# An RWKV block on one core: v kept in PSUM, f2*v on VectorE, decay factors from relu and exp on ScalarE

**Trace summary.** The page is one execution under the profiler, slowest core; times in us unless marked ns, Lnnn a source line. Parts: engine busy times, 40 slices in busy tenths (PEclk is TensorE's granted clock), DMA queues, the critical chain, the costliest instruction groups (busy, mean ns, idle before and its releaser), DMA issues.

```text
span 162.8 us, 1927 instructions
## 1 busy us (share of the span) xinstructions
PE 136.2 (84%) x521; PEld 92.8 (57%) x521; DVE 139.3 (86%) x311; ACT 93.1 (57%) x184; POOL 95.3 (59%) x97
## 2 busy tenths in 40 slices
PE   6999997699883698599596639999992799999981
PEld 6964443273550363264262639986781678888871
DVE  3688999999999999999999999849989436888773
ACT  3348779494771791873836541789661346644750
POOL 2005078969383573655689599599939953300760
PEclk9999999999999789869999975999999569999999
DMA  4980000000000000000000000000000000000066
GB/s 122 363 322 0 2 0 0 4 2 0 0 0 0 0 0 2 0 2 0 0 4 0 0 0 0 0 4 0 2 2 0 0 0 0 0 4 0 0 258 258
DMA packets 2890, 5.50 MB, mean 34 GB/s; under 512 B 448, under 2 KB 448, under 8 KB 2880
## 3 DMA queue, kind: packets, MB, share of 16 engines
q1 hardware_dynamic: 2880, 5.38, 9.1%
HBM read 3.28 MB, written 2.10 MB: 33 GB/s over the span
## 4 chain that ended last, share of the span: by engine, by line
DVE 37%; PE 30%; issue 15%; POOL 13%; ACT 2%; DVEq 1%; POOLq 0%
PE bank L873 6%; POOL xn L264 6%; DVE bb L598 6%; DVE num L617 6%; PE bank L869 5%; PE bank L870 5%; DVE aa L608 5%; DVE st L534 4%; POOL h_lo L252 4%; DVE er L590 4%; PE bank L765 3%; DVE f L584 3%; DVE pp L576 2%; PE bank L845 2%; DVE mv L538 2%
## 5 line engine op out<-in xcount | busy, mean ns | idle before, releaser
L796 PE MATMUL bank<-hh,w_now 128*128 128x512 f32 x48 | 26.6, 637 | 0.0
L797 PE MATMUL bank<-hh,w_prev 128*128 128x512 f32 x48 | 25.7, 617 | 0.0
L213 POOL TENSOR_TENSOR f<-pp 128x512 f32<-128x512 f32 x8 | 10.9, 1367 | 24.0 <-DVE pp L576 23.8
L264 POOL TENSOR_SCALAR xn<-xs,nm,rs 128x128 f32<-128x128 f32 x32 | 23.1, 735 | 2.5 <-DVE rs L697 2.5
L860 PEld LDWEIGHTS bank<-wo_gT,num 128*128 128x128 f32 x64 | 16.0, 326 | 7.3 <-POOL num L243 4.3
L229 POOL TENSOR_TENSOR num<-num,aa 128x512 f32<-128x512 f32 x7 | 11.0, 1569 | 15.7 <-DVE aa L608 15.7
L818 PE MATMUL bank<-pp,minus_ident 128*128 128x512 f32 x16 | 9.5, 676 | 11.6 <-DVE f L584 11.5
L860 PE MATMUL bank<-wo_gT,num 128*128 128x128 f32 x64 | 15.7, 393 | 4.1 <-POOL num L243 4.1
L797 PEld LDWEIGHTS bank<-hh,w_prev 128*128 128x128 f32 x48 | 9.7, 201 | 12.6 <-issue 12.6
L252 POOL TENSOR_TENSOR h_lo<-h,h_hi 128x512 fp32r<-128x512 f32 x8 | 11.4, 1420 | 9.1 <-ACT h L380 9.1
L534 DVE BATCH_NORM_STATS2 st<-xs 128x6 f32<-128x128 f32 x64 | 13.7, 274 | 0.7 <-DMA xs<-x 0.7
(11 more groups left out here) (121 smaller groups left out, 336.3 us busy)
## 6 DMA issues: line engine op xcount, KB each, us to landing
xs<-x SPq DMA_DIRECT2D x8, 256.0 KB, 5.6
out<-xs SPq DMA_DIRECT2D x8, 256.0 KB, 2.0
w_ffn<-ffn_w SPq DMA_DIRECT2D x1, 512.0 KB, 5.3
w_att<-att_w SPq DMA_DIRECT2D x1, 384.0 KB, 3.8
w_att<-att_w SPq DMA_DIRECT2D x1, 256.0 KB, 4.2
cols<-small SPq DMA_DIRECT2D x1, 7.0 KB, 1.6
```

Source lines behind the costliest of these rows:

```text
L264: last = g.tensor_scalar(xn2[:, k, j * C:(j + 1) * C], xs[:, c, j * C:(j + 1) * C], nm2[:, c, j:j + 1], rs2[:, c, j:j + 1], ALU.add, ALU.mult)
L796: t_.matmul(bank[:, :], w_now[:, n, :], hh[:, m, o + 1:o + 1 + NT], start=True, stop=False)
L797: t_.matmul(bank[:, :], w_prev[:, n, :], hh[:, m, o:o + NT], start=False, stop=True).then_inc(S[done], 1)
```

**Old kernel.**

| what | value |
|---|---|
| median of 3 runs | 164.33 us (163.35 to 164.59) |
| span of the profiled execution (it has no time of its own beside the three runs) | 162.8 us |
| busy share of the span: PE, VectorE, ScalarE, GpSimd | 84%, 86%, 57%, 59% |
| 56 to 69 us, busy of 13 us: PE, VectorE, ScalarE, GpSimd | 10.38, 12.90, 7.55, 7.09 us |
| chain of waits by engine: VectorE, TensorE, issue, GpSimd, ScalarE | 37%, 30%, 15%, 13%, 2% |
| subtraction d1 on GpSimd (L213), f2*v on GpSimd (L222), mean of 8 | 1367 ns, 1453 ns |
| copy of v to SBUF on ScalarE (L321), mean in 55 to 83 us | 568 ns |

**Computes.**

```python
# w = -exp(w_decay); k, v, r: projections of h and of the token before it
q  = maximum(p, u + k_t);  e1 = exp(p - q);      e2 = exp(u + k_t - q)
y  = (e1 * a + e2 * v_t) / (e1 * b + e2)
q2 = maximum(p + w, k_t);  f1 = exp(p + w - q2); f2 = exp(k_t - q2)
a, b, p = f1 * a + f2 * v_t, f1 * b + f2, q2
# attention out = (sigmoid(r) * y) @ Wo;  x = x + ga * out
```

**Modification.** The ScalarE copy of v is dropped; f2*v and the weighting read v from PSUM, from two banks in turn. f2*v moves from GpSimd to VectorE. Both subtractions are dropped: once minus_p has left k minus the earlier p in PSUM (call it x), ScalarE computes relu(x + exp(decay)) and relu(w - x) and the exp of minus each, f1 and f2. minus_p now waits for the scan of p and no longer for d2. The stage orders and leads of all four engines are new. The last weighting moves into the pipeline. The diff, its core:

```diff
@@ -123,8 +123,9 @@
 
         banks = [ctx.enter_context(nc.psum_tensor(f"bank{i}", [P, NT], F32)) for i in range(8)]
 
-        T1_PS, K_PS, V_PS, R_PS, WO_PS, T2_PS = banks[0], banks[1:3], banks[3], banks[4], banks[5], banks[6:8]
-        MOD_PS, WOG_PS = banks[6], banks[7]
+        T1_PS, K_PS, R_PS, WO_PS, T2_PS = banks[0], banks[1:3], banks[4], banks[5], banks[6:8]
+        V_PS = [banks[7], banks[3]]
+        MOD_PS, WOG_PS = banks[6], banks[6]
 
         G_PS = [banks[1:4], [banks[0], banks[4], banks[5]]]
         UOC_PS, OT_PS = banks[1], banks[6:8]
@@ -205,22 +206,6 @@
                 for k in range(2):
                     g.memset(tile[:, k, 0:1], 0.0).then_inc(S["edges_set"], 1)
 
-            def d1(c):
-
-                k, (m, o) = c % RING, at(c)
-                after(pool, "p_ready", c)
-                after(pool, "a_ready", c, RING)
-                g.tensor_tensor(f1[:, k, :], pp[:, m, o:o + NT], pp[:, m, o + 1:o + 1 + NT],
-                                ALU.subtract).then_inc(S["d1_ready"], 1)
-
-            def f2v_(c):
-
-                k = c % RING
-                after(pool, "f2_ready", c)
-                after(pool, "v_ready", c)
-                after(pool, "a_ready", c, RING)
-                g.tensor_tensor(f2v[:, k, :], f2[:, k, :], vs[:, k, :], ALU.mult).then_inc(S["f2v_ready"], 1)
-
             def num_(c):
 
                 k, (m, o) = c % RING, at(c)
@@ -242,7 +227,7 @@
                 after(pool, "rg_ready", c)
                 g.tensor_tensor(num[:, k, :], num[:, k, :], den[:, k, :], ALU.mult).then_inc(S["y_ready"], 1)
 
-            pipeline((y, -4), (d1, -2), (logs, -3), (num_, -3), (f2v_, -2),
+            pipeline((logs, -3), (y, -4), (num_, -3),
                      ends=dict(num_=N - 1, logs=N - 1, y=N - 1))
 
             def h2_low(c):
@@ -283,7 +268,7 @@
             a.preload_act_table_set("natural_log_exp_and_others")
             act.wait_ge(S["small_in"], 16)
             a.activation(silu_e[:], cols[:, COND:COND + B], ACT.Exp, scale=-1.0).then_inc(S["silu_exp"], 1)
-            a.activation(w_col[:], col(DECAY), ACT.Exp).then_inc(S["decay_exp"], 1)
+            a.activation(w_abs[:], col(DECAY), ACT.Exp).then_inc(S["decay_exp"], 1)
             act.wait_ge(S["eps_set"], 1)
 
             def rstd1(c):
@@ -313,24 +298,44 @@
                              T1_PS[:, :].rearrange("q (j p) -> q p j", j=J), ACT.Identity,
                              scale=mod(CA, c // CPB), bias=mod(SA, c // CPB)).then_inc(S["h_ready"], 1)
 
-            def evac_v(c):
-                k = c % RING
-                after(act, "v_done", c)
-                after(act, "wv_ready", c, RING)
-                after(act, "f2v_ready", c, RING)
-                a.copy(vs[:, k, :], V_PS[:, :]).then_inc(S["v_ready"], 1)
-
             def exp_r(c):
                 k = c % RING
                 after(act, "r_done", c)
                 after(act, "logs_ready", c, RING)
                 a.activation(er[:, k, :], R_PS[:, :], ACT.Exp, scale=-1.0).then_inc(S["er_ready"], 1)
 
+            def rise(c):
+
+                k = c % RING
+                after(act, "minus_p_done", c)
+                after(act, "a_ready", c, RING)
+                after(act, "b_ready", c, RING)
+                if c == 0:
+                    act.wait_ge(S["decay_exp"], 1)
+                a.activation(f1[:, k, :], K_PS[c % 2][:, :], ACT.Relu, bias=w_abs[:, 0:1]).then_inc(S["rise_ready"], 1)
+
+            def exp_f1(c):
+
+                k = c % RING
+                after(act, "rise_ready", c)
+                a.activation(f1[:, k, :], f1[:, k, :], ACT.Exp, scale=-1.0).then_inc(S["f1_ready"], 1)
+
+            def fall(c):
+
+                k = c % RING
+                after(act, "minus_p_done", c)
+                after(act, "a_ready", c, RING)
+                after(act, "b_ready", c, RING)
+                if c == 0:
+                    act.wait_ge(S["w_ready"], 1)
+                a.activation(f2[:, k, :], K_PS[c % 2][:, :], ACT.Relu, scale=-1.0,
+                             bias=w_col[:, 0:1]).then_inc(S["fall_ready"], 1)
+
             def exp_f2(c):
 
                 k = c % RING
-                after(act, "d2_ready", c)
-                a.activation(f2[:, k, :], f2[:, k, :], ACT.Exp).then_inc(S["f2_ready"], 1)
+                after(act, "fall_ready", c)
+                a.activation(f2[:, k, :], f2[:, k, :], ACT.Exp, scale=-1.0).then_inc(S["f2_ready"], 1)
 
             def exp_e(c):
@@ -339,14 +344,6 @@
                 after(act, "den_ready", c, RING)
                 after(act, "wv_ready", c, RING)
                 a.activation(ev[:, k, :], K_PS[c % 2][:, :], ACT.Exp, bias=col(FIRST)).then_inc(S["e_ready"], 1)
-
-            def exp_f1(c):
-
-                k = c % RING
-                after(act, "d1_ready", c)
-                if c == 0:
-                    act.wait_ge(S["w_ready"], 1)
-                a.activation(f1[:, k, :], f1[:, k, :], ACT.Exp, bias=w_col[:, 0:1]).then_inc(S["f1_ready"], 1)
 
             def ln_r(c):
                 k = c % RING
@@ -388,8 +385,8 @@
                 after(act, "lnvar2", c)
                 a.activation(rs2[:, c, :], lv2[:, c, :], ACT.Exp, scale=-0.5).then_inc(S["rstd2_ready"], 1)
 
-            pipeline((exp_f1, -2), (rstd1, 0), (exp_r, -2), (exp_rg, -3), (exp_e, -2), (norm1, 0), (ln_r, -2),
-                     (ln_den, -2), (rstd2, -6), (evac_v, -1), (evac_h, 0), (exp_f2, -1),
+            pipeline((exp_f1, -2), (exp_r, -2), (rstd2, -7), (rstd1, 0), (norm1, 0), (ln_r, -2), (ln_den, -2),
+                     (evac_h, 0), (exp_rg, -2), (fall, -1), (rise, -1), (exp_f2, -1), (exp_e, -1),
                      ends=dict(rstd2=N // 2))
@@ -460,7 +457,7 @@
                 v.tensor_scalar(one_minus[:], cols[:, MIXK:MIXR + 1], -1.0, 1.0, ALU.mult,
                                 ALU.add).then_inc(S["mix_ready"], 1)
                 dve.wait_ge(S["decay_exp"], 1)
-                v.tensor_scalar(w_col[:], w_col[:], -1.0, None, ALU.mult).then_inc(S["w_ready"], 1)
+                v.tensor_scalar(w_col[:], w_abs[:], -1.0, None, ALU.mult).then_inc(S["w_ready"], 1)
                 dve.wait_ge(S["w_ready"], 1)
                 dve.wait_ge(S["eps_set"], 2)
                 v.tensor_scalar(w_full[:], w_full[:], w_col[:, 0:1], None, ALU.add).then_inc(S["w_ready"], 1)
@@ -566,7 +563,6 @@
                     dve.wait_ge(S["w_ready"], 2)
                     dve.wait_ge(S["edges_set"], 6)
                 after(dve, "p_ready", c, 1)
-                after(dve, "d1_ready", c, 2 * CPB)
                 after(dve, "minus_p_done", c, 2 * CPB)
                 if c % CPB == 0:
@@ -576,13 +572,13 @@
                 v.tensor_tensor_scan(pp[:, m, o + 1:o + 1 + NT], w_full[:], K_PS[k][:, :], pp[:, m, o:o + 1],
                                      ALU.add, ALU.max).then_inc(S["p_ready"], 1)
 
-            def d2(c):
-
-                k, (m, o) = c % RING, at(c)
-                after(dve, "p_ready", c)
-                after(dve, "f2v_ready", c, RING)
-                v.tensor_tensor(f2[:, k, :], K_PS[c % 2][:, :], pp[:, m, o + 1:o + 1 + NT],
-                                ALU.subtract).then_inc(S["d2_ready"], 1)
+            def f2v_(c):
+
+                k = c % RING
+                after(dve, "f2_ready", c)
+                after(dve, "v_done", c)
+                after(dve, "a_ready", c, RING)
+                v.tensor_tensor(f2v[:, k, :], f2[:, k, :], V_PS[c % 2][:, :], ALU.mult).then_inc(S["f2v_ready"], 1)
 
             def cap_r(c):
                 k = c % RING
@@ -612,9 +608,9 @@
 
                 k = c % RING
                 after(dve, "e_ready", c)
-                after(dve, "v_ready", c)
+                after(dve, "v_done", c)
                 after(dve, "wo_done", c, RING)
-                v.scalar_tensor_tensor(out=num[:, k, :], in0=ev[:, k, :], scalar=CAP, in1=vs[:, k, :],
+                v.scalar_tensor_tensor(out=num[:, k, :], in0=ev[:, k, :], scalar=CAP, in1=V_PS[c % 2][:, :],
                                        op0=ALU.min, op1=ALU.mult).then_inc(S["wv_ready"], 1)
 
             def den_(c):
@@ -657,15 +653,14 @@
                 after(dve, "rg_ready", N - 1)
                 v.tensor_tensor(num[:, k, :], num[:, k, :], den[:, k, :], ALU.mult).then_inc(S["last_y"], 1)
 
-            pipeline((stats1, 0), (scan_a, -3), (stats2, -5), (minus_mean1, 0), (scan_b, -2), (cap_r, -2), (run_max,
-                     -1), (den_, -2), (residual, -4), (d2, -1), (weigh_v, -2),
-                     ends=dict(scan_a=N - 1, scan_b=N - 1, cap_r=N - 1, den_=N - 1, weigh_v=N - 1, residual=5, stats2=4))
+            pipeline((stats1, 0), (f2v_, -2), (scan_b, -2), (minus_mean1, 0), (cap_r, -2), (den_, -2),
+                     (run_max, -1), (weigh_v, -2), (scan_a, -2), (stats2, -6), (residual, -4),
+                     ends=dict(scan_a=N - 1, scan_b=N - 1, cap_r=N - 1, den_=N - 1, residual=5, stats2=4))
 
             scan_b(N - 1)
             cap_r(N - 1)
```

(26 more changed lines are left out.)

**After the run.** Run time went down by 5.9%.

The changed kernel takes 154.54 us (median of 4 runs, 152.87 to 154.86) against 164.04 us (163.35 to 164.59, 4 runs) before: ratio 0.941, 95% interval 0.937 to 0.946. The profiled execution has a span of 153.1 us and took 154.86 us.

A forecast was written before the change was run, and what follows sets the result against it. VectorE was taken to set the pace between about 40 and 90 us. Four or five crowded chunks 2 us shorter gave 8 to 10 us, the tail about 1; 164.3 less 9.5 is 154.8, predicted 155.0, range 150.0 to 161.5.

The forecast's parts named there:

- The mechanism: VectorE, about 40 to 90 us: no gain by instruction count; waiting inside its instructions beside GpSimd shrinks, up to 3.1 us per chunk.
- The price of f2*v on VectorE: VectorE, each chunk: f2*v, one operand in PSUM, costs the same 0.68 us as the subtraction that goes.
- The saving per instruction: VectorE, per chunk: scan of b and cap lose 1.10 us each, weighting 0.88; up to 3.1 of 12.8 us.
- chunks of about 10.8 us, 2 us less, for the four or five chunks that are crowded: Crowded chunks, about 40 to 90 us: not all 3.1 us arrives, given ScalarE's load; 8 to 10 us in total.
- 9 of the remaining 9.7 us: ScalarE, per crowded chunk: works this long after two relu passes replace one copy, net about 0.6 us more, and waits in order.
- the first three may gain nothing: First three chunks: possibly no saving from the change, as they are already short.
- already near 10 us: First three chunks: their assumed length before the change, the reason they may gain nothing.
- strongest counter-case: Serial path scan, minus_p, relu, exp, scan sets a 13 us period in all eight chunks: 167 us; slower given 0.07.
- The tail: End of the chunk pipeline: GpSimd's f2*v of the last chunk goes, about 1 us; kernel's second half untouched.

**Why the prediction was right, and which of its steps missed.**

**What was predicted and measured.** The prediction was 155.0 us, from a gain of 8 to 10 us. Measured were 154.5 us against 164.0.

**The mechanism: right, and shown.** The prediction said that VectorE gains nothing by instruction count, and that its instructions get shorter because fewer of them overlap a GpSimd instruction. VectorE's busy time fell from 139.3 to 122.4 us with 311 instructions in both kernels. The main cause of the outcome is this: several of VectorE's instructions (the scan of b, the cap on the exponential of r, the weighting with v, in two chunks the denominator) were held up while a GpSimd instruction ran beside them. These groups got shorter by 17.6 us and the scan of a longer by 1.0, which is 16.6 of the 16.9 us. With one useless GpSimd product put back beside the scan of b, that scan took 2.39 us instead of 1.29, and the kernel 163.1 us instead of 154.5; each interval between two scans of p grew by what was held up in it, to 0.02 us. The Trainium skill, page "SBUF — State Buffer", section "Who interferes with whom", says: "A DVE instruction with two SBUF inputs contends with a GpSimd instruction that reads SBUF". The traces agree: the scan with both inputs in SBUF took 2.37 us beside GpSimd before the change and 1.29 alone after it, and the weighting with v in PSUM took 0.67 us beside a GpSimd instruction.

**The price of f2*v on VectorE: right.** It was put at the 0.68 us of the subtraction that goes, and took 682 ns.

**The saving per instruction: right in size, for three chunks.** The sum had 1.10 us for the scan of b, 1.10 for the cap and 0.88 for the weighting, 3.1 us a chunk. In the three crowded chunks, those of 12.1 to 13.9 us, they measured 1.08, 1.00 and 0.89 us. The cap was 0.1 us too large, since its short length was taken as the 0.32 us of a row in the chain of waits, which leaves out its overlap with the scan ahead of it; on the timeline it is 0.40. In the other chunks the scan of b had next to nothing to lose (1.25 to 1.41 us before). What was left out is that the scan of a, moved up a place in the order, now meets GpSimd: it takes 1.40 us on average instead of 1.27, and GpSimd's product beside it 2.2 us.

**The step that failed: "chunks of about 10.8 us, 2 us less, for the four or five chunks that are crowded".** There were three such intervals. They went from 13.9, 12.8 and 12.1 us to 11.0, 9.6 and 9.1 us, 3.0 us less each and 9.0 us in sum. The 10.8 us left 1.1 us of each chunk's saving to ScalarE. That was about right on average: VectorE idled 2.0, 0.8 and 0 us more in the three, 0.9 us on average. What the step did not have is other work that left these intervals: 1.23 us of the second norm's statistics in each of the first two, which the new order takes later, and in the first a denominator that had been held up (1.67 to 0.69 us). So that each interval shrank by about the 3.1 us of the three instructions is luck. The load put on ScalarE, "9 of the remaining 9.7 us", was too high as well: its recorded durations add up to 8.7 to 9.3 us for such an interval, but it was busy 8.9, 7.6 and 7.2 us, since the records overlap (one relu is recorded from 53.22 to 53.91 us, and the next pass starts at 53.80).

**The second step that failed: "the first three may gain nothing".** They were called "already near 10 us", and took 7.0, 9.6 and 8.3 us. The first interval between scans of p grew from 7.0 to 9.1 us. There the serial path shows that the prediction named as its strongest counter-case, the way from the scan of p over TensorE and ScalarE's factors to the next scan. The first f2*v waited 1.86 us for ScalarE's f2, and the first scan of b began at 17.56 us instead of 16.29. In the same interval the denominator now stands ahead of the next scan of p, another 0.69 us. The same path held two later intervals: VectorE idled 2.2 us in the fourth, and 2.1 us in the last, which took 9.7 us instead of 9.5 although VectorE's work in it fell by 1.9 us. It never came to the 13 us and the loss in every chunk that the counter-case had.

**The tail: too small.** About 1 us was expected, for the f2*v that GpSimd no longer has ahead of its last product (1.45 us), and 2.4 us came, although 2.5 us of statistics were moved there. VectorE's cap, denominator and two weightings behind the last scan of p also lost 3.3 us of hold-up, which the prediction did not count. Which of these set the 2.4 us was not tested. So one part was taken too small (1 instead of 2.4 us), one too optimistically (0 instead of plus 2.1), and one was spread over too many chunks with too little in each. That they cancelled to 0.5 us is luck.

**Where the rest of VectorE's 16.9 us went.** The time fell by 9.5 us. VectorE now idles 8.3 us ahead of f2*v and the scan of b until ScalarE has the factors. With those made earlier by ScalarE's order alone, the waits fell by 1.9 us and the eight scans of p came closer by 1.9 us, but the kernel took 154.3 us, within the noise of 154.5: the second half did not finish sooner. That these waits can be turned into time at the end was therefore not shown.

**The share of the parts.** With v copied and f2*v on GpSimd again the kernel took 160.2 us; with the two subtractions again, the one on GpSimd ahead of its other work, 158.7 us; with the orders of before 160.2 us. So none of the three parts carries the gain alone. The first and the third lengthen VectorE's instructions by way of GpSimd (8.7 us more with v copied, 6.6 us with the old orders), but they change its waits too: with the old orders it waited 7.3 us for ScalarE's part of the first norm, all of it in the first three intervals between scans of p, where 4.5 of the 5.8 us lost between these scans arose. With the second taken back, VectorE has 5.5 us of subtraction more and 5.5 us more in the scan of a.

**What to carry to other kernels.**

Where VectorE and GpSimd work side by side, look at one operation's length in several places: if the same shape takes 1.3 us here and 2.4 us there, look for the other engine's instruction beside the long one; here that time could be won without any fewer instructions. Three means were used together: work off GpSimd, one of VectorE's two inputs left in PSUM, and an order in which GpSimd runs beside instructions that are not held up (the weighting with v in PSUM). Look too at whether the time won becomes waiting: half of it did here. After each move look at where the moved or new instruction stands in its engine's order: the same subtraction on GpSimd cost 161.8 us behind a sum that waits, and 158.7 us ahead of it.

**What the runs showed of the hardware that was not expected.**

- The hold-up goes both ways, and where the starts lay further apart than in the next point, the one that came second paid. GpSimd's product took 1.27 us alone and 2.18 us when it started 0.21 us behind the scan of a; the scan beside it took 1.34 us instead of 1.28.
- When both started within 0.05 us, after the same wait, the recorded starts did not tell who went first. In the run with the useless product GpSimd went first in five of six such pairs although VectorE's start was recorded earlier (scan of b from 60.69 with 2.39 us, GpSimd from 60.74 with its usual 1.27 us); in the first pair VectorE did (scan of b from 17.77 with 1.29 us, GpSimd from 17.82 with 2.30 us).
- A 128x512 VectorE instruction with one input only, the cap (a minimum with a constant, SBUF to SBUF, 0.42 us alone), was held up as well, to 1.42 us. The scan of p, with one input in PSUM, kept to 1.26 to 1.28 us in all eight chunks of both kernels, in three of them (from 28.89, 37.21 and 85.50 us before the change) with a GpSimd instruction beside it.
